# Criss-cross attention: the column stage mixed four columns a step on four row tiles, with the first row group mixed ahead of the last step

**Profile.** How to read it: one execution, slowest core, us unless ns; L and a number is a source line. 1 busy time by engine, 2 the same in 40 slices (tenths; PEclk the granted TensorE clock), 3 DMA queues, 4 the chain that set the end, 5 groups by cost and what they waited for, 6 DMA issues and landing times.

```text
span 504.2 us, 14351 instructions; the slowest of 8 cores (495.2 to 504.2 us)
## 1 busy us (share of the span) xinstructions
PE 485.5 (96%) x5086; PEld 459.0 (91%) x5087; DVE 323.9 (64%) x525; ACT 195.7 (39%) x605; POOL 114.6 (23%) x129
## 2 busy tenths in 40 slices
PE   7699999799999999979999999999999999999997
PEld 5588888579999999879999999999999999999997
DVE  3789998667676665445666656665655666656662
ACT  4378887656777778611111211111111111121110
POOL 4447774754433310100000100000100000010000
PEclk9689999969999999969999999999999999999999
DMA  7998885635666668955777777777767877778433
GB/s 212 323 325 249 249 260 204 144 103 161 183 177 186 175 179 208 229 140 184 216 199 233 229 215 215 213 222 208 199 210 230 225 224 197 213 220 245 169 127 125
DMA packets 39764, 103.69 MB, mean 206 GB/s; under 512 B 5648, under 2 KB 11792, under 8 KB 39696
## 3 DMA queue, kind: packets, MB, share of 16 engines
q1 hardware_dynamic: 39696, 102.78, 70.5%
HBM read 80.35 MB, written 22.41 MB: 204 GB/s over the span
## 4 chain that ended last, share of the span: by engine, by line
PE 90%; DMA 3%; DVE 2%; POOL 2%; issue 1%; ACT 1%; SPq 1%; DVEq 0%; ACTq 0%; POOLq 0%
PE bank L560 16%; PE bank L605 14%; PE bank L641 14%; PE bank L642 13%; PE bank L646 13%; PE bank L464 4%; PE bank L479 4%; PE bank L493 4%; PE bank L484 3%; PE bank L482 3%; PE bank L506 2%; DMA xa<-xt 2%; DMA e_in<-row_exps 1%; ACT e_rows L676 1%; POOL k_cols L444 1%
## 5 line engine op out<-in xcount | busy, mean ns | idle before, releaser
L641 PE MATMUL bank<-mix_hi,w_v_hi 128*128 128x384 f32 x384 | 132.2, 344 | 0.0
L642 PE MATMUL bank<-mix_hi,w_v_lo 128*128 128x384 f32 x384 | 129.8, 338 | 0.0
L923 DVE TENSOR_TENSOR mix_sum<-bank,mixed 128x384 f32<-128x384 f32 x96 | 75.4, 849 | 54.1 <-PE bank L605 54.1
L560 PE MATMUL bank<-pt_cols,xc 128*128 128x96 f32 x768 | 93.9, 280 | 0.9 <-ACT pt_cols L714 0.3
L560 PEld LDWEIGHTS bank<-pt_cols,xc 128*128 128x128 f32 x768 | 90.8, 196 | 1.9 <-issue 1.8
L646 PE MATMUL bank<-mix_lo,w_v_hi 128*128 128x384 f32 x384 | 82.5, 336 | 0.0
L454 POOL TENSOR_TENSOR e_in<-e_in,factor_t 96x384 f32<-96x384 f32 x24 | 20.8, 866 | 264.6 <-DMA e_in<-row_exps 237.9
L939 DVE SCALAR_TENSOR_TENSOR xo<-bank,bias_out,xo 128x384 f32<-128x384 f32 x96 | 57.0, 612 | 34.2 <-PE bank L646 34.2
L605 PEld LDWEIGHTS bank<-pt_rows,xr 32*128 32x128 f32 x2304 | 69.0, 192 | 9.3 <-issue 9.3
L605 PE MATMUL bank<-pt_rows,xr 32*128 32x96 f32 x2304 | 72.9, 279 | 3.5 <-DVE mix_sum L923 3.2
L641 PEld LDWEIGHTS bank<-mix_hi,w_v_hi 128*128 128x128 f32 x384 | 72.7, 189 | 0.1
(11 more groups left out here) (62 smaller groups left out, 509.9 us busy)
## 6 DMA issues: line engine op xcount, KB each, us to landing
xc<-x SPq DMA_DIRECT2D x96, 192.0 KB, 3.2
xr<-x SPq DMA_DIRECT2D x96, 192.0 KB, 4.6
xo<-xt SPq DMA_DIRECT2D x24, 768.0 KB, 6.5
out<-xo SPq DMA_DIRECT2D x23, 768.0 KB, 3.9
xa<-xt SPq DMA_DIRECT2D x22, 768.0 KB, 7.2
row_exps<-e_rows SPq DMA_DIRECT2D x24, 144.0 KB, 4.0
e_in<-row_exps SPq DMA_DIRECT2D x24, 144.0 KB, 5.2
xa<-xt SPq DMA_DIRECT2D x8, 192.0 KB, 5.4
```

The lines of the kernel that those rows point to most:

```text
L560: last = nc.tensor.matmul(bank[B_Z[s]][:, k * H:(k + 1) * H], xc[n % XC][:, k * P:(k + 1) * P], pt_cols[i % 2][:, s * H:(s + 1) * H], star ...
L641: nc.tensor.matmul(y, w_v[0][:, k, cols], mix_hi[g % 2][:, k, :], start=k == 0, stop=False)
L642: nc.tensor.matmul(y, w_v[1][:, k, cols], mix_hi[g % 2][:, k, :], start=False, stop=False)
L923: nc.vector.tensor_tensor(mix_sum[g % 2][:, :, r * W:(r + 1) * W], bank[C_Z[r]][:, 0:KC * W].rearrange("c (k w) -> c k w", k=KC), mixed[:, ...
```

**Starting point.**

| | us |
|---|---|
| median of 3 runs (lowest to highest) | 502.9 (502.44 to 503.6) |
| profiled execution, its own time | 505.78 |
| its span, slowest core (all cores 495.2 to 504.2) | 504.2 |
| TensorE busy | 485.5 (96%) |
| VectorE busy | 323.9 (64%) |
| ScalarE busy | 195.7 (39%) |
| column mix products, L560 | 93.9 |
| row mix products, L605 | 72.9 |

**Task.**

```python
# B, H, W, C = 8, 96, 96, 512; Wq, Wk are (512, 64), Wv is (512, 512), all float32
q = x @ Wq + bq;  k = x @ Wk + bk;  v = x @ Wv + bv
sv = einsum('bhwc,bgwc->bhwg', q, k)        # scores down the column w
sv = where(eye(H)[:, None, :], -1e30, sv)   # a pixel is left out of its own column
sh = einsum('bhwc,bhuc->bhwu', q, k)        # scores along the row h
a = softmax(concatenate([sv, sh], -1), -1)
av, ah = a[..., :H], a[..., H:]
y = einsum('bhwg,bgwc->bhwc', av, v) + einsum('bhwu,bhuc->bhwc', ah, v)
return y * gamma + x
```

**Change tried.** Columns go four a step (24 steps). The pixels of a step lie as four strips of 32 partitions in three parts, as in the row stage, so that the padding and its zeroing are gone; the weights are turned three products a step. The accumulation runs over three parts in four banks, out of six taken in turn. Scores use one bank, one step at a time, where two steps were scored together on two row halves. The first steps are single chunks of the softmax chain. At the end `turn_p_rows(0)` runs inside step 22 and `mix_rows(0)` ahead of step 23; VectorE adds the first 92 columns of it during the last step. The last steps' copies are shared two and two. Two halves of `w_v_raw` are loaded in turn. Idle products are placed anew, at the end of stage A and between the stages.

```diff
-S = 3
+S = 4
+SINGLE = 3
-    chunks = [range(1)] + [range(i, min(i + CHUNK, GC)) for i in range(1, GC, CHUNK)]
+    chunks = [range(i, i + 1) for i in range(SINGLE)] + [range(i, min(i + CHUNK, GC)) for i in range(SINGLE, GC, CHUNK)]
-    XC = 8
+    XC = 3
-    B_Z, B_PT, B_S, B_NMAX, B_SUM, B_F = (0, 1, 2), 3, (4, 5, 6, 7), 1, 2, 4
-    C_Z, C_PT, C_Y = (6, 0, 1, 7), 3, (4, 5, 2)
+    B_Z, B_PT, B_S, B_NMAX, B_SUM, B_F = (0, 1, 2, 4, 6, 7), 3, 5, 1, 2, 5
+    C_Z, C_PT, C_Y = (0, 1, 5, 3), 2, (4, 6, 7)
...
+    def z_bank(i, s):
+        return bank[B_Z[(i * S + s) % len(B_Z)]]
+    def act_cols(i):
+        return (0, 2, 3) if i < GC - 2 else ((2, 0) if i == GC - 2 else (0, 2))
+    def dve_cols(i):
+        return (1,) if i < GC - 2 else ((3, 1) if i == GC - 2 else (1, 3))
...
-        pipeline(GR, [(0, project_kq), (-2, score_rows)])
+        def bridge_rows(g):
+            if g == GR - 1:
+                stay_warm(5, IDLE_A)
+        pipeline(GR, [(0, project_kq), (-2, bridge_rows), (-2, score_rows)])
...
-            for s in range(S):
-                score_col(i, s)
-                score_col(i + 1, s)
...
+        def score_cols(i):
             pe.wait_ge(q_cols_made, i + 1)
             pe.wait_ge(k_cols_made, i + 1)
+            if i >= 1:
+                pe.wait_ge(col_scores_masked, i)
             for s in range(S):
                 score_col(i, s)
...
         def turn_p_cols(i):
-            for s in range(S):
-                last = turn(bank[B_PT][0:L, s * H:(s + 1) * H], p_cols[chunk_of[i] % PC][:, in_chunk(i, s), :], H)
+            for part in range(PARTS):
+                last = turn(bank[B_PT][:, part * H:(part + 1) * H], p_cols[i % PB][:, part, :, :].rearrange("h s l -> h (s l)"), H)
...
         def mix_cols(i):
-            for s in range(S):
-                n = i * S + s
-                pe.wait_ge(xc_loaded[n % XC], (n // XC + 1) * 16)
-                if i >= 1:
-                    pe.wait_ge(col_kept[s], i)
-                for k in range(KC):
-                    last = nc.tensor.matmul(bank[B_Z[s]][:, k * H:(k + 1) * H], xc[n % XC][:, k * P:(k + 1) * P],
-                                            pt_cols[i % 2][:, s * H:(s + 1) * H], start=True, stop=True)
-                last.then_inc(col_mixed[s], 1)
+            pe.wait_ge(xc_loaded[i % XC], (i // XC + 1) * S * 16)
+            if i == GC - 1:
+                pe.wait_ge(col_kept_act, kept_by_act(i - 1))
+                pe.wait_ge(col_kept_dve, kept_by_dve(i - 1))
+            elif i >= 1:
+                pe.wait_ge(col_kept_act, kept_by_act(i - 2) + 1)
+                pe.wait_ge(col_kept_dve, kept_by_dve(i - 2) + 1)
+            for part in range(PARTS):
+                for k in range(KC):
+                    for s in range(S):
+                        strip = slice(s * STRIP, (s + 1) * STRIP)
+                        last = nc.tensor.matmul(z_bank(i, s)[:, k * H:(k + 1) * H], xc[i % XC][strip, part, k * P:(k + 1) * P],
+                                                pt_cols[i % 2][strip, part, :], start=part == 0 and k == 0,
+                                                stop=part == PARTS - 1, skip_group_check=True)
+                if part == 0:
+                    turn_first_rows(i)
+            last.then_inc(col_mixed, 1)
+        def mix_first_rows(i):
             if i == GC - 1:
+                mix_rows(0)
...
+        score_cols(0)
+        turn_stats(0)
+        score_cols(1)
+        stay_warm(3, B_Z[0])
+        turn_stats(2)
+        stay_warm(2, B_Z[0])
+        score_cols(2)
+        stay_warm(5, B_Z[0])
+        turn_p_cols(0)
+        score_cols(3)
+        stay_warm(2, B_Z[0])
+        pipeline(GC, [(1, within(turn_p_cols, SINGLE + 1, GC)), (1, turn_factor), (4, within(score_cols, 4, 5)),
+                      (5, within(score_cols, 7, 8)), (6, within(score_cols, 9, GC)), (0, mix_first_rows), (0, mix_cols),
+                      (1, within(turn_p_cols, 1, SINGLE + 1)), (5, within(score_cols, 5, 7)), (6, within(score_cols, 8, 9))])
...
-        pipeline(GR, [(2, within(turn_p_rows, 1, 2)), (1, mix_rows), (2, within(turn_p_rows, 2, GR)), (0, project_v)])
+        pe.wait_ge(col_kept_act, kept_by_act(GC - 2) + 1)
+        turn_p_rows(1)
+        pe.wait_ge(col_kept_dve, kept_by_dve(GC - 2) + 1)
+        pe.wait_ge(wv_hi_made, KC)
+        for _ in range(5):
+            nc.tensor.matmul(bank[C_Y[0]][:, :], w_v[0][:, 0, 0:P], w_v[0][:, 0, :], start=True, stop=True)
+        pipeline(GR, [(1, within(mix_rows, 1, GR)), (2, within(turn_p_rows, 2, GR)), (0, project_v)])
...
+        def add_first_rows(i):
+            if i == GC - 1:
+                dve.wait_ge(col_kept_act, kept_by_act(GC - 2))
+                dve.wait_ge(col_kept_dve, kept_by_dve(GC - 2))
+                dve.wait_ge(wv_lo_made, KC)
+                for r in range(R):
+                    dve.wait_ge(row_mixed[r], 1)
+                    add_part(0, r, slice(0, W - S))
```

More of the change, by code:

```diff
@@ L111, in criss_cross_attention @@
     low = Place(nc, LOW_BASE, SBUF_BASE)
-    xc_low = [low.tensor(f"xc{i}", [P, C]) for i in range(2 * S, XC)]
-    w_v_raw = low.tensor("w_v_raw", [P, KC, C])
+    xc_low = low.tensor("xc2", [P, PARTS, C])
+    w_v_raw = low.tensor("w_v_raw", [P, 2, C])
     k_cols = [low.tensor(f"k_cols{i}", [P, S, H]) for i in range(2)]
+    q_cols = [low.tensor("q_cols0", [P, S, H])]
     b = Place(nc, keep.offset, SBUF_END)
[L118 to L122, removed]
+    xc = [b.tensor(f"xc{i}", [P, PARTS, C]) for i in range(2)] + [xc_low]
+    q_cols.append(b.tensor("q_cols1", [P, S, H]))
+    pt_cols = [b.tensor(f"pt_cols{i}", [P, PARTS, H]) for i in range(2)]
+    p_cols = [b.tensor(f"p_cols{i}", [H, PARTS, S, STRIP]) for i in range(PB)]
     per_query = b.tensor("per_query", [H, 8, 2, SC])
@@ L140, in criss_cross_attention @@
     xr.append(c.tensor("xr1", [P, PARTS, C]))
-    assert PARTS == S and PARTS * STRIP == W
-    c.offset = keep.offset + S * 4 * C + 2 * 4 * S * H
+    assert PARTS * STRIP == W and S == R
     mix_hi.append(c.tensor("mix_hi1", [P, KC, TOK], FP32R))
     xo = [c.tensor(f"xo{i}", [P, KC, TOK]) for i in range(2)]
[L146 to L149, removed]
+    sum_at = [LOW_BASE + 4 * KC * TOK, LOW_BASE]
+    mix_sum = [nc.alloc_sbuf_tensor_at(f"mix_sum{i}", [P, KC, TOK], FP32, offset=sum_at[i]) for i in range(2)]
+    mix_lo = [nc.alloc_sbuf_tensor_at(f"mix_lo{i}", [P, KC, TOK], FP32R, offset=sum_at[i]) for i in range(2)]
     ctx = ExitStack()
@@ L283, in mixed_col, with mixed_bank, kept_by_act, kept_by_dve @@
         return mixed[:, :, i * S + s, :]
-    def mixed_bank(s):
-        return bank[B_Z[s]][:, 0:KC * H].rearrange("c (k h) -> c k h", k=KC)
+    def z_bank(i, s):
+        return bank[B_Z[(i * S + s) % len(B_Z)]]
+    def mixed_bank(i, s):
+        return z_bank(i, s)[:, 0:KC * H].rearrange("c (k h) -> c k h", k=KC)
+    def act_cols(i):
+        return (0, 2, 3) if i < GC - 2 else ((2, 0) if i == GC - 2 else (0, 2))
+    def dve_cols(i):
+        return (1,) if i < GC - 2 else ((3, 1) if i == GC - 2 else (1, 3))
+    def kept_by_act(i):
+        return sum(len(act_cols(n)) for n in range(i + 1))
+    def kept_by_dve(i):
+        return sum(len(dve_cols(n)) for n in range(i + 1))
     block = ctx.enter_context(nc.Block())
@@ L326, in load_w_v @@
         def load_w_v(k):
-            sp.dma_start(w_v_raw[:, k, :], w_v_in[:, k, :]).then_inc(w_v_loaded[k], 16)
+            if k >= 2:
+                sp.wait_ge(wv_lo_made, k - 1)
+            sp.dma_start(w_v_raw[:, k % 2, :], w_v_in[:, k, :]).then_inc(w_v_loaded[k], 16)
         for g in range(GR):
             load_xa(g)
-        for k in range(KC):
+        for k in range(2):
             load_w_v(k)
@@ L343, in load_row @@
             elif g == 1 and r == 0:
-                for c in range(S):
-                    wait_col_mixed(W - XC + c)
+                sp.wait_ge(col_mixed, (GC - 1) // XC * XC + 1)
             sp.dma_start(xr[g % 2][r * STRIP:(r + 1) * STRIP, :, :], x[n].rearrange("(i p) c -> p i c", i=PARTS)).then_inc(
@@ L499, in _ @@
         pe.wait_ge(w_kq_hi_made, 1)
-        pipeline(GR, [(0, project_kq), (-2, score_rows)])
+        def bridge_rows(g):
+            if g == GR - 1:
+                stay_warm(5, IDLE_A)
+        pipeline(GR, [(0, project_kq), (-2, bridge_rows), (-2, score_rows)])
         def score_col(i, s):
             u, half = i // 2, slice((i % 2) * D, (i % 2 + 1) * D)
-            last = nc.tensor.matmul(bank[B_S[i % 4]][0:H, s * L:(s + 1) * L], q_cols[u % 2][half, s, :],
+            last = nc.tensor.matmul(bank[B_S][0:H, s * L:(s + 1) * L], q_cols[u % 2][half, s, :],
                                     k_cols[u % 2][half, s, :], start=True, stop=True)
@@ L542, in turn_p_cols @@
         def turn_p_cols(i):
[L543 removed]
+            pe.wait_ge(p_cols_made, i + 1)
             if i >= 1:
                 pe.wait_ge(pt_cols_made, i)
[L546 to L547 removed]
+            for part in range(PARTS):
```

(81 more changed lines are left out.)

151 lines of the change are left out of this document (62 added, 89 removed).

**After the run.** Change in run time: +7.1%.

After the change the kernel takes 541.4 us (median of 4 runs, 537.4 to 545.8) against 503.25 us before (4 runs, 502.4 to 505.3): the ratio is 1.071, 95% interval 1.067 to 1.076. It is 7% slower. The profiled execution of the kernel after has a span of 540.4 us on its slowest core, 525.9 to 540.4 us over all cores. In two of the four executions after (540.8 and 545.8 us), and in one of 571.5 us in experiment 6, one die ran longer at a lower clock; all ratios are of the other executions.

A forecast was written before the change was run, and what follows sets the result against it. TensorE was taken to set the pace of the column stage. From 502.9 us, 8.5 for the steps, 6 for the handover and 2.5 for the start were taken off: 486 us, range 478 to 496.

The forecast's parts named there:

- the price of the column stage: Column stage: 24 steps of 4.1 us, 98.5 us in all, against 107 us before.
- A step of four columns: Column stage, one step: mix 2.86, turns about 0.35, scores 0.9, together 4.1 us.
- That TensorE sets the pace: Column stage: TensorE never idles in the steady part; ScalarE needs about 3.4 us a step, below TensorE.
- 8.5 us less over all steps: Column stage: saving claimed for 24 steps at 98.5 us against 107 us for 96 columns before.
- The start: Start of column stage: four steps of scores before the first mix instead of seven; 2.5 us less.
- The handover: Column to row stage: about 3.5 us of idling and perhaps 5 us of clock cost go; counted as 6 less.
- The way to the other side: Column stage: ScalarE's copies and exponentials set 4.6 us a step, low-clock stretches stay; about 506 us, slower 0.08.
- both low-clock stretches: Half-clock stretches at the column stage's start and at the handover, to about 229 us; both stay in the slower case.

The follow-up runs named there:

- experiment 6: Kernel after the change, with the pixel loads of steps 18 to 23 bringing 256 of 512 channels; 534.0 us, ratio 1.059.

**Why the prediction was wrong.**

The forecast was 486 us, 17 us faster; the kernel takes 541.4 us, 38 us slower.

The step that failed is the price of the column stage: 24 steps of 4.1 us, laid end to end at full clock because TensorE was held to set the pace. The price of a step was right at full clock; that TensorE would neither wait nor lose its clock was not.

The main cause: TensorE ran much of the column stage at half clock. From 100 to 245 us it was granted 1.2 GHz for 68 us (median of the cores), against 7 us before. Half clock doubles the time of what runs under it. From the first mix to the first projection the stage grew by 28 us: about 60 us more of half clock cost 30 us, TensorE's idle time grew by 11 us, and about 12 us are work that the change did save, an estimate from the difference. The first mix itself came 4.5 us later. Two things together made it. The change made TensorE wait, at first for VectorE's mask over a single score bank, later for VectorE's queue and for pixels; and the clock fell at such pauses. And with products on row tiles it sometimes stayed low long after: on the slowest core it was half from 185 to 211 us with TensorE busy all the time. Taking away either part gave about the same. With three score banks instead of one, the row tiles kept, the kernel took 530.8 us and half clock fell to 46 us. With products over all 128 partitions and the same waits in the program it took 532.5 us and 22 us, although its mix needs 22 us more at full clock. With both, it took 527.7 us and 12 us. The part of the row tiles is shown best in the first six steps, where the full-array kernel idled as long as the kernel after (5.2 and 5.1 us, nearly all of it for VectorE's masks) and had 16 us of half clock instead of 34. Later its idle time and its number of records fell as well, so there the shares of tiles, waits and record count are not separated.

The Trainium skill says in "TensorE: Matmul & The Clock Gate", section "What's actually happening", that "the default state is throttled, and activity releases the throttle". The kernel before agrees: on its slowest core the clock at the start of the column stage was half from 99.5 us and back at full at 109.8 us, after some 9 us of products. The row-tiled stretch on the slowest core of the kernel after differs: from 185 to 205 us TensorE was busy all the time and the clock was not released. The measurement decides.

Point by point:

- A step of four columns was priced at 4.1 us: mix 2.86, turns 0.35, scores 0.9. Right: 4.10 us at full clock, with 2.86, 0.40 and 0.84 to 0.86.
- That TensorE sets the pace was tested against ScalarE alone and failed. VectorE was never priced. It was 66% busy in the steady part before (32.9 of 50 us) and is 61% busy in the kernel after, but it works in order, and a chunk of normalisation lies ahead of the mask and the copy that the next step needs. At full clock a pair of steps takes 9.2 us instead of 8.2. With the normalisation and GpSimd's gather cut to a few values, steps ran at 4.10 us in places and the kernel took 530.9 us.
- The clock was taken to be 1.0 in the steps, without a reason given. Before, it was so under full-array products without gaps, and both went. Instead of 8.5 us less over all steps, steps 6 to 17 alone took 4.3 us more (57.7 against 53.4).
- The start was put at 2.5 us less, since fewer scores come before the first mix. The first mix came 4.5 us later and the first six steps took 47.2 us instead of 30.3. With seven steps of scores ahead on four banks TensorE idled 2.2 us there; with three or four steps ahead on one bank each score waits for a mask, and each mask for a score. Three score banks gave 8.7 us of it back.
- The handover was put at 6 us less. From the last step to the first projection the time did fall, from 16.3 to 9.1 us, and with it the idle time (4.1 to 1.0 us) and the half clock (7 to 1 us) that the forecast wanted to save. But the first row group's mix only moved ahead, and the five steps that now hold it took 35.6 us instead of 20.7, with 22 us at half clock: together 7.7 us more. There 0.79 MB of pixels a step come together with the first row group's transfers and the value weights. With half of the late pixels the kernel took 534.0 us and those steps 25.9 us.
- The way to the other side was named as ScalarE's copies and exponentials at 4.6 us a step with both low-clock stretches kept, 506 us. A pace of 4.6 us was seen, but VectorE set it: the column mixes of the slowest core waited for ScalarE's copies 1.1 us in all, and ScalarE was busy 2.9 us a step, less than the 3.4 us forecast. The low clock was not kept but multiplied.

What stays open: why row-tiled products hold the clock low in some stretches and keep it at 1.0 in others (158 to 174 us on the slowest core of the kernel after, with TensorE idle 1.7 us of the 16), and why the same pause costs one core 27 us of half clock and its neighbours 3.4. And about 24 us over the kernel before remain in the kernel with neither tiles nor mask waits. Its first projection comes 22 us later: 4 us before the first mix, 8 in steps 0 to 5, 11 in steps 6 to 17 (64.8 against 53.4 us) and none behind. Of these 11 us, 6.7 are TensorE's idle time, nearly all for copies, since in that kernel a mix waits for all four copies of the step before, and the rest is the longer work of a step.

**What to carry to other kernels.**

A price per step from another stage's rows holds only at that stage's clock: ask what will open gaps, and what kind of product runs after them. An engine at 60% busy can set the pace if what the others wait for stands behind a long piece of its own queue; walk through one step of its order before taking it out of the sum. Double buffers given up (four score banks to one) and a lead made shorter (seven steps to three) are paid at the start of the stage, where nothing has been built up yet: here 17 us in six steps.

**What the runs showed of the hardware that was not expected.**

- Row-tiled products at 100% busy under a granted clock of 0.50 for 20 us and more: 27 us on one core of the kernel after, 20 us on two cores with three score banks. Where the column mixes were full-array products, half clock that began within the column steps never lasted longer than 7 us on any core, and in the kernel before none began there. Most pauses in steps 6 to 17 cost the row-tiled kernels no more than that either: the long stretches came on some cores and not on others.
- VectorE's operations with two SBUF inputs beside GpSimd's copies: 0.81 us for a 96 x 8 product that takes 0.16 us alone, and two 96 x 384 normalisations in 2.28 us, against 1.02 us for two without such copies. GpSimd's copies lengthened too, from 0.84 to 1.07 us.
- Scores of two steps on different row halves run side by side (0.057 us a record); on one half they take 0.105.
- TensorE stopped within a mix, between products that no semaphore separates, mostly late in the column stage. From the chain of waits of the kernel after:

```profile
231.22 3.26 PE bank L566 x73
234.49 1.10 issue
235.58 1.64 PE bank L566 x23
```

73 records, 1.10 us of nothing, and the other 23. With three score banks one such gap lasted 3.57 us. The kernel has 13,218 TensorE records against 10,173 before. In the two kernels with full-array mixes throughout (10,146 and 10,148 records) no core shows such a gap in a column mix, although all the pixels are loaded. That instructions arrived late over the busy DMA engines would fit; it was not tested by itself.
